# Attention scores as matmuls on 32 rows, the maxima of two heads in one instruction, exponentials one bank at a time

## The edit

`qz` and `kz` go, with the DMAs and the ScalarE copies that filled them. Every score matmul contracts over the head's own strip of 32 partitions of `stack` (24 rows, or 25 with the maximum). The PSUM banks are dealt out anew: two buffers of two banks for the maxima, two of one bank for the exponentials. One VectorE instruction takes the maxima of two heads (2 x 512 scores for each of 128 rows), eight a tile instead of sixteen; ScalarE takes sixteen exponentials of 512 columns a tile instead of eight of 1024. The value matmuls are called in four blocks as before, each after its four exponentials. The probabilities' layout, the waits' counts and the places in the turn follow. The feed-forwards use the same banks under other names.

```diff
         xn_v = sb("xn_v", [P, TILES * D])
-        qz = sb("qz", [P, NB, S], f32r)
-        kz = sb("kz", [P, NB, S], f32r)
...
         y_all = big[:, 4096:8192].rearrange("p (n k d) -> p n k d", n=TILES, k=2)
-        prob = big[:, :].rearrange("p (a b c s) -> p a b c s", a=2, b=NB, c=2)
+        prob = big[:, :].rearrange("p (c b s) -> p c b s", c=NC, b=NB)
...
 
-        S0 = ps("S0", [P, 512])
-        S1 = ps("S1", [P, 512])
-        ST0 = ps("ST0", [P, 1024])
-        ST1 = ps("ST1", [P, 1024])
+        S0 = ps("S0", [P, 1024])
+        S1 = ps("S1", [P, 1024])
+        ST0 = ps("ST0", [P, 512])
+        ST1 = ps("ST1", [P, 512])
         PVB = ps("PVB", [P, 512])
         MISC = ps("MISC", [P, 512])
         SB = [S0, S1]
         ST = [ST0, ST1]
-        gate_p = [S0[:, :], S1[:, :]]
-        up_p = [ST0[:, 0:512], ST0[:, 512:1024]]
-        hT_p = [ST1[:, 0:512], ST1[:, 512:1024]]
+        LT = [S0[:, 0:512], S1[:, 0:512]]
+        gate_p = [S0[:, 0:512], S1[:, 0:512]]
+        up_p = [S0[:, 512:1024], S1[:, 512:1024]]
+        hT_p = [ST0[:, :], ST1[:, :]]
         xg_p = PVB[:, 0:P]
...
 
-                wait(sp, a_st, n * 8 - 24 if not isinstance(n, int) or n >= 4 else 0)
+                wait(sp, a_st, n * 16 - 48 if not isinstance(n, int) or n >= 4 else 0)
...
-            def fill_qz(it, c, b):
-
-                n = tile_no(it, c)
-
-                wait(sp, a_s, n * 16 + NC * b - 12)
-                sp.dma_start(qz[32 * b:32 * b + KROWS, b, :].bitcast(f32), qk_hop[c % 2, 0, 32 * b:32 * b + KROWS, :])\
-                    .then_inc(a_qz[b], 16)
-
             def max_write(it, c):
...
                     pool.memset(stack[:, S:2 * S].bitcast(f32), 1.0).then_inc(init_ready, 1)
-                    pool.memset(qz[:, :, :].bitcast(f32), 0.0)
-                    pool.memset(kz[:, :, :].bitcast(f32), 0.0).then_inc(init_ready, 1)
+                    pool.memset(stack[:, 3072:4096].bitcast(f32), 0.0).then_inc(init_ready, 1)
                     for e in LO_POOL:
...
 
-                n, cp, b = tile_no(it, c), k // NB, k % NB
-                act.wait_ge(a_st, n * 8 + k + 1)
-
-                wait(act, a_pv, n * 2 + cp - 1)
-                act.activation(prob[:, cp, b, :, :].rearrange("p c s -> p (c s)"), ST[k % 2][:, :], ACT.Exp,
-                               scale=HD ** -0.5).then_inc(a_exp, 1)
-
-            def fill_kz(it, c, b):
-
-                n, r = tile_no(it, c), c % 4
-                act.wait_ge(a_stacked[r], quarter_no(it, c) * 16 + 16)
-
-                wait(act, a_st, n * 8 + b - 3)
-                rows = slice(32 * b, 32 * b + KROWS + 1)
-                act.activation(kz[rows, b, :], k_st(r)[rows, :].bitcast(f32), ACT.Copy).then_inc(a_kz, 1)
...
                     split_act(act, 1, 0)
-                for k in range(8):
-                    if k == 1 and ok(c + 1):
+                for k in range(16):
+                    if k == 2 and ok(c + 1):
                         negm(it, c + 1)
-                    if k == 6 and ok(c + 4):
+                    if k == 12 and ok(c + 4):
                         xa_evac(it, c + 4)
-                    if k == 7 and ok(c + 4):
+                    if k == 14 and ok(c + 4):
                         qk_evac(it, c + 4)
                     if ok(c):
                         exps(it, c, k)
-                    if k < 2 and ok(c):
-                        fill_kz(it, c, k + 2)
-                    if 4 <= k < 6 and ok(c + 1):
-                        fill_kz(it, c + 1, k - 4)
-                    if k == 1 and ok(c - 2):
+                    if k == 3 and ok(c - 2):
                         vals_hi(it, c - 2)
-                    if k == 2 and ok(c - 1):
+                    if k == 5 and ok(c - 1):
                         o_evac(it, c - 1)
-                    if k == 3 and ok(c - 2):
+                    if k == 7 and ok(c - 2):
                         op_evac(it, c - 2)
             for_turns(act, turn)
...
             def row_max(it, c, u):
                 n = tile_no(it, c)
-                dve.wait_ge(a_s, n * 16 + u + 1)
-                dve.tensor_reduce(mx[:, c % 2, u:u + 1], SB[u % 2][:, :], X, ALU.max).then_inc(a_max, 1)
+                dve.wait_ge(a_s, n * 8 + u + 1)
+                ch, pair = u // 2, u % 2
+                dve.tensor_reduce(mx[:, c % 2, :].rearrange("p (b c) -> p b c", b=NB)[:, 2 * pair:2 * pair + 2, ch],
+                                  SB[u % 2][:, :].rearrange("p (b t) -> p b t", b=2), X, ALU.max).then_inc(a_max, 1)
...
 
-                    dve.wait_ge(a_pv, 2 * TILES)
+                    dve.wait_ge(a_pv, NC * TILES)
                     norm_dve(dve, 1, 0)
                 for u in range(16):
-                    if ok(c + 2):
-                        row_max(it, c + 2, u)
+                    if u % 2 == 0 and ok(c + 2):
+                        row_max(it, c + 2, u // 2)
                     if u == 0 and ok(c - 2):
...
         def attention_pe(pe):
-            def cols(t, b, c=None):
-                t = t[:, b, :]
+            def head(t, b, rows, c=None):
+
+                t = t[BLK * b:BLK * b + rows, :]
                 return t if c is None else t[:, P * c:P * (c + 1)]
 
             def scores_for_max(it, c, u):
 
                 n, r = tile_no(it, c), c % 4
-                b, ch = u // NC, u % NC
-                if ch == 0:
-                    if b == 0:
-                        pe.wait_ge(a_stacked[r], quarter_no(it, c) * 16 + 16)
-                    pe.wait_ge(a_qz[b], n * 16 + 16)
-
-                wait(pe, a_max, n * 16 + u - 1)
-                pe.matmul(SB[u % 2][:, :], qz[:, b, P * ch:P * (ch + 1)], k_st(r), start=True, stop=True).then_inc(a_s, 1)
+                ch, pair = u // 2, u % 2
+                if u == 0:
+                    pe.wait_ge(a_stacked[r], quarter_no(it, c) * 16 + 16)
+
+                wait(pe, a_max, n * 8 + u - 1)
+                for h in range(2):
+                    b = 2 * pair + h
+                    ins = pe.matmul(SB[u % 2][:, 512 * h:512 * (h + 1)], head(q_st(r), b, KROWS, ch),
+                                    head(k_st(r), b, KROWS), start=True, stop=True)
+                ins.then_inc(a_s, 1)
 
             def scores(it, c, k):
 
                 n, r = tile_no(it, c), c % 4
-                cp, b = k // NB, k % NB
+                ch, b = k // NB, k % NB
                 if k == 0:
                     pe.wait_ge(a_mrow[r], quarter_no(it, c) * 64 + 64)
-                if cp == 0:
-                    pe.wait_ge(a_kz, n * NB + b + 1)
-                wait(pe, a_exp, n * 8 + k - 1)
-                for cc in range(2):
-                    ch = 2 * cp + cc
-                    ins = pe.matmul(ST[k % 2][:, 512 * cc:512 * (cc + 1)], kz[:, b, P * ch:P * (ch + 1)], q_st(r),
-                                    start=True, stop=True)
-                ins.then_inc(a_st, 1)
-
-            def values(it, c, cp, cc):
-
-                n = tile_no(it, c)
-                if cc == 0:
-                    pe.wait_ge(a_exp, n * 8 + 4 * cp + 4)
-                if cp == 0 and cc == 0:
+                wait(pe, a_exp, n * 16 + k - 1)
+                pe.matmul(ST[k % 2][:, :], head(k_st(r), b, KROWS + 1, ch), head(q_st(r), b, KROWS + 1),
+                          start=True, stop=True).then_inc(a_st, 1)
+
+            def values(it, c, ch):
+
+                n = tile_no(it, c)
+                pe.wait_ge(a_exp, n * 16 + NB * ch + NB)
+                if ch == 0:
                     pe.wait_ge(a_v, n + 1)
 
                     wait(pe, a_o, n)
                     wait(pe, a_oA, n - 1)
                 for b in range(NB):
-                    ins = pe.matmul(PVB[32 * b:32 * b + 32, :], v_st[:, c % 4, b, 2 * cp + cc, :], prob[:, cp, b, cc, :],
-                                    start=(cp == 0 and cc == 0), stop=(cp == 1 and cc == 1))
-                if cc == 1:
-                    ins.then_inc(a_pv, 1)
+                    ins = pe.matmul(PVB[32 * b:32 * b + 32, :], v_st[:, c % 4, b, ch, :], prob[:, ch, b, :],
+                                    start=(ch == 0), stop=(ch == NC - 1))
+                ins.then_inc(a_pv, 1)
 
             def max_t(it, c):
...
                     logits_pe(pe, 1, 0)
-                for k in range(8):
-                    if ok(c + 2):
-                        scores_for_max(it, c + 2, 2 * k)
-                    if k == 7 and ok(c + 4):
+                for k in range(16):
+                    if k % 2 == 0 and ok(c + 2):
+                        scores_for_max(it, c + 2, k // 2)
+                    if k == 15 and ok(c + 4):
                         qk(it, c + 4)
                     if ok(c):
                         scores(it, c, k)
-                    if ok(c + 2):
-                        scores_for_max(it, c + 2, 2 * k + 1)
-                    if k == 0 and ok(c + 1):
+                    if k == 1 and ok(c + 1):
                         max_t(it, c + 1)
-                    if k < 2 and ok(c - 1):
```

(69 more changed lines are left out.)

## The computation

```python
x = x + 0.5 * _L0_ffn_ref(_layernorm(x), ...)
x = x + _L0_attn_ref(_layernorm(x), Wqkv, bqkv, Wo, bo)
x = x + 0.5 * _L0_ffn_ref(_layernorm(x), ...)

# attention; qkv is reshaped straight to (B, H, S, 3 * hd)
qkv = x @ Wqkv.T + bqkv
qkv = qkv.reshape(B, H, S, 3 * hd)
q, k, v = jnp.split(qkv, 3, axis=-1)
scores = jnp.einsum('bhsd,bhtd->bhst', q, k) * (1.0 / math.sqrt(hd))
attn = jax.nn.softmax(scores, axis=-1)
vals = jnp.einsum('bhst,bhtd->bhsd', attn, v)
return vals.reshape(B, S, D) @ Wo.T + bo
```

## Where the time went without the edit

| | before |
|---|---|
| time, median of 3 | 675.0 us |
| span of the profiled execution | 674.1 us |
| TensorE busy (matmul / weight load) | 528.2 / 364.6 us |
| VectorE busy | 451.7 us |
| ScalarE busy | 359.5 us |
| GpSimd busy | 307.1 us |
| mean granted TensorE clock | 0.911 of full speed |

### Its profile

The page is one execution under the profiler, slowest core; times in us unless marked ns, Lnnn a source line. Parts: engine busy times, 40 slices in busy tenths (PEclk is TensorE's granted clock), DMA queues, the critical chain, the costliest instruction groups (busy, mean ns, idle before and its releaser), DMA issues.

```text
span 674.1 us, 12777 instructions
## 1 busy us (share of the span) xinstructions
PE 528.2 (78%) x3440; PEld 364.6 (54%) x3441; DVE 451.7 (67%) x979; ACT 359.5 (53%) x675; POOL 307.1 (46%) x658
## 2 busy tenths in 40 slices
PE   0601699999943899999999999998631599999960
PEld 0501588888842454445444544442331488888860
DVE  4699366666632888888888888881338466566645
ACT  1350355555521137888888888889410255555530
POOL 4373588888842112222222233111320478888840
PEclk9999999999985559999999999999855599999995
DMA  8660011111113343544455444410121011111106
GB/s 270 209 196 1 24 44 47 44 46 44 47 37 87 80 89 83 130 116 102 111 114 116 99 105 118 113 37 24 49 81 44 24 37 48 42 44 47 43 32 187
DMA packets 110375, 54.07 MB, mean 80 GB/s; under 512 B 72896, under 2 KB 96832, under 8 KB 110336
## 3 DMA queue, kind: packets, MB, share of 16 engines
q1 hardware_dynamic: 105216, 43.10, 25.3%
q0 software_dynamic: 5120, 10.50, 5.3%
HBM read 30.89 MB, written 22.68 MB: 79 GB/s over the span
## 4 chain that ended last, share of the span: by engine, by line
PE 52%; DVE 21%; issue 8%; POOL 8%; DMA 6%; ACT 3%; SPq 1%; POOLq 0%; DVEq 0%; ACTq 0%
PE S L1223 10%; PE PVB L1251 8%; PE MISC L1203 8%; DVE mx L1057 6%; PE ST L1236 4%; PE ST L1195 4%; POOL big L544 3%; PE S L1187 2%; PE S L1189 2%; PE ST L1189 2%; PE S L1188 2%; PE ST L1187 2%; PE ST L1188 2%; POOL y_tok L554 2%; DMA big<-x_tok,row_now 2%
## 5 line engine op out<-in xcount | busy, mean ns | idle before, releaser
L1057 DVE TENSOR_REDUCE mx<-S 128x1 f32<-128x512 f32 x256 | 170.9, 683 | 34.4 <-PE S L1223 32.6
L731 ACT ACTIVATE big<-ST 128x1024 f32<-128x1024 f32 x128 | 130.4, 1021 | 26.0 <-PE ST L1236 24.2
L1223 PE MATMUL S<-stack,qz 128*128 128x512 f32 x256 | 123.7, 491 | 8.1 <-DVE mx L1057 3.0
L1203 PE MATMUL MISC<-w_exp,stack 128*128 x640 | 95.8, 292 | 2.7 <-DVE big L1006 2.7
L997 DVE TENSOR_TENSOR big<-ST,big 128x512 f32<-128x512 f32 x80 | 55.3, 692 | 61.3 <-ACT big L703 46.1
L1223 PEld LDWEIGHTS S<-stack,qz 128*128 128x128 f32 x256 | 51.9, 204 | 78.5 <-DVE mx L1057 47.5
L544 POOL DMA_INDIRECT big<-x_tok,row_now x80 | 80.3, 1004 | 13.6 <-issue 13.6
L554 POOL DMA_INDIRECT y_tok<-big,row_now x80 | 79.9, 999 | 12.6 <-issue 9.7
L1203 PEld LDWEIGHTS MISC<-w_exp,stack 128*128 128x128 f32 x640 | 81.2, 189 | 3.5 <-issue 3.5
L1236 PE MATMUL ST<-stack,kz 128*128 128x512 f32 x256 | 82.5, 405 | 0.6 <-ACT big L731 0.2
L1000 DVE TENSOR_TENSOR stack<-ST,stack 128x512 fp32r<-128x512 f32 x80 | 55.4, 692 | 25.2 <-ACT stack L707 25.2
(11 more groups left out here) (164 smaller groups left out, 869.6 us busy)
## 6 DMA issues: line engine op xcount, KB each, us to landing
stack<-qk_hop SPq DMA_DIRECT2D x16, 512.0 KB, 4.0
qk_hop<-qk_hl SPq DMA_DIRECT2D x96, 64.0 KB, 2.0
big<-in_w_gate_up SPq DMA_DIRECT2D x8, 512.0 KB, 5.0
x_tok<-xn_v SPq DMA_DIRECT2D x4, 1024.0 KB, 6.8
att_hop<-o_sb SPq DMA_DIRECT2D x16, 256.0 KB, 4.2
qz<-qk_hop SPq DMA_DIRECT2D x64, 48.0 KB
big<-in_w_down SPq DMA_DIRECT2D x8, 256.0 KB, 5.4
yg<-y_tok SPq DMA_DIRECT2D x16, 128.0 KB, 2.2
```

The lines of the kernel that those rows point to most:

```text
L731: act.activation(prob[:, cp, b, :, :].rearrange("p c s -> p (c s)"), ST[k % 2][:, :], ACT.Exp, scale=HD ** -0.5).then_inc(a_exp, 1)
L1057: dve.tensor_reduce(mx[:, c % 2, u:u + 1], SB[u % 2][:, :], X, ALU.max).then_inc(a_max, 1)
L1203: ins = pe.matmul(y_p, src[:, r, P * k:P * (k + 1)], flat[:, ds(w_down + (2048 + 256 * k), 2 * D)], start=(k == 0 and part == 0), stop=(k ...
L1223: pe.matmul(SB[u % 2][:, :], qz[:, b, P * ch:P * (ch + 1)], k_st(r), start=True, stop=True).then_inc(a_s, 1)
```

## Expected

No engine was taken as full: VectorE, ScalarE and TensorE hold each other in step in attention. Saving 1.2 us a tile less 0.3 leaves 0.9 for 16 tiles, 14 us: 675 - 14 = 661 us, likely 645 to 688.

## On the chip

Run time went up by 20.3%.

The changed kernel takes 810.6 us (median of 4 runs, 809.4 to 812.8) beside 674.7 us for the kernel before: ratio 1.203, 95% interval 1.200 to 1.205. It is slower by 136 us. From the page of the kernel after: one of the rows of 40 slices, and the chain by engine, of its span of 809.3 us (a slice is 20.2 us).

The account below looks back on a forecast made before the run.

Parts of the forecast that it names:

- gain 0.9: Attention's steady part: 1.2 us saved per tile less 0.3 us taken back, for each of 16 tiles.
- the sum that led to 661 us: Attention: 0.9 us off each of 16 tiles, 14 us from 675, with nothing outside attention.
- the full clock of before: Attention's steady part: TensorE at 2.4 GHz, its 99% being modelled occupancy.
- the slow case: Attention: 32-row matmuls keep TensorE at 1.2 GHz; 18.7 us a tile instead of 14.96, about 735 us; slower had 0.26.
- VectorE's saving: Attention's maxima: eight of two banks instead of sixteen of one save about 1.2 us of 13.1 us per tile.
- The exponentials: ScalarE in attention: sixteen at about 0.59 us replace eight at 1.02 us, adding 1.3 us a tile.
- the 0.3 us set aside for shorter buffers: Attention, per tile: each exponentials' score buffer covers 0.6 us instead of 1.0, with value matmuls between refills.
- ScalarE's copies: Attention: four copies a tile into the padded key buffer, 0.625 us each, go, saving 2.5 us.
- matmuls on different strips overlap: TensorE in attention: of its 32 score matmuls a tile, pairs on different row strips may overlap; no separate saving given.
- little outside attention changed: Rest of the kernel: the forecast counted nothing outside attention.

## Looking back

### Why the prediction was wrong

The forecast was 661 us, 14 us faster; the kernel took 810.6 us, 136 us slower.

**The main cause is TensorE's clock.** With the score matmuls on 32 rows in the kernel before, and the fills of the padded buffers gone with that, the clock stood at 1.2 GHz through attention and the kernel took 799.6 us against 674.2. With the other parts of the change and the matmuls on 128 rows the clock was at 2.4 GHz and it took 711.0 us. A tile, one of sixteen that attention goes through, takes 24.9 us in the changed kernel instead of 14.9, and an unchanged block of value matmuls 1.93 us instead of 1.06. What the clock is worth shows in the changed kernel with two more 128-row matmuls ahead of each maximum, where the clock moved within one execution: 19.9 us a tile at the full clock, 32.9 us at half. The changed kernel should not take longer at the full clock than that one did with its added work, so by that run at least 5.0 of the 10.0 us lost on each tile are the clock's. An estimate of its full share: the added work cost 32.9 - 24.9 = 8.0 us a tile at half clock, hence about 4.0 at full, which would put the changed kernel at 15.9 us a tile at full clock and the clock's part at 9 us. By that estimate the change loses 1 us a tile even at the full clock, where the forecast had it gain 0.9. No run held the changed kernel itself at the full clock.

**The forecast named this and gave "slower" 0.26.** It saw that the clock was at half in attention's opening with TensorE occupied 94%, and described a stage that stays there. But the sum that led to 661 us kept the full clock of before for the steady part and put the loss of it at nothing, without a reason. That is the step that failed. The score matmuls that ran when the clock rose at 250 us were on 128 rows, though only 24 or 25 of those held anything but zeros; the change kept their number and not their rows. The rows alone don't decide it either: with half of the score matmuls on 32 rows the clock was full with the steps of before (723.0 us) and mostly at 0.5 to 0.6 with the new steps (821.7 to 840.5 us). Why stays open.

**The price of the slow case was too low.** The sum for it gave 18.7 us a tile and 735 us; measured were 24.9 us. It counted score and value matmuls only. Projections, transposes and the value projection are on TensorE too and also run at half speed, about 3.5 us a tile by their starts in the timeline (309.5 to 334.4 us), and with TensorE occupied 89% there are some 2.7 us of waits in a tile. Together they are the size of the difference.

**The terms at full clock had the wrong sum.** VectorE's saving was sized well: 1.1 us a tile with 1.22 us for each two-bank maximum, forecast 1.2. The exponentials were too: 0.596 us, forecast 0.59. In attention's opening, ahead of the first exponentials, a tile went from 14.6 to 12.2 us, with the clock at half in both kernels. In the steady part the 0.3 us set aside for shorter buffers was far too small: with 128-row matmuls and the full clock a tile took 17.7 us, 2.8 more than before. Of that 1.1 us was a wait that the forecast didn't look for, and that the changed kernel has too (8.3 us in seven tiles). The value block needs VectorE's last projection step; before, TensorE had the scores of three more maxima to go through between the scores ahead of that step and the block, and so found the step done; after the change it had none. With that one step moved ahead the tile took 16.65 us and the kernel 699.0 instead of 711.0 us. Of the 2.8 us, 1.7 remain. In them ScalarE waits 2.4 us a tile for scores, 1.5 before, and TensorE 0.4 us for copies whose place that experiment chose and not the change; they are not divided further.

**ScalarE's copies were not the limit.** The forecast counted 2.5 us a tile saved on ScalarE. In the kernel before with only the exponentials' matmuls on 32 rows those copies were gone and the clock was at full, and it took 723.0 us: TensorE was occupied all the time and ScalarE waited 5.9 us a tile for scores (48.8 us from 280 to 420 us). Passing from 128-row to 32-row matmuls and back held TensorE up by 0.38 us. What the copies' end is worth with all matmuls on one shape at the full clock, no run shows.

**What held:** matmuls on different strips overlap (a pair in 0.79 us at half clock, one alone also 0.79), and little outside attention changed (3.9 us less ahead of it, 1.6 more behind).

### What to carry to other kernels

Padding a contraction to 128 rows with zeros can be what keeps TensorE at its full clock: before it is taken out, read the granted clock in the stretch, and ask whether it would still rise; here the full clock was worth at least 5 us on a tile of 25. Before only some matmuls of an inner loop go to another shape, price the passages: with copies saved and the clock at full, a kernel whose inner loop went from 128-row to 32-row matmuls and back took 723.0 us instead of 674.2. When instructions are merged, recount for each wait how much work lies between its two ends in program order: a wait that had three instructions of slack before had none after, and that alone was 12 us.

### What the runs showed of the hardware

- The clock stood at 1.2 GHz with TensorE occupied 97% by 32-row and value matmuls, and at 2.4 GHz with it occupied 89% by 128-row and value matmuls. Matmuls on 128 rows weren't enough by themselves: in attention's opening of the kernel before, 128-row score matmuls had TensorE occupied 94% from 225 to 235 us and the clock was 1.2 GHz; it rose at 250 us, after the first exponentials' matmuls had started at 247 us.
- The clock isn't steady everywhere: with two 128-row matmuls added ahead of each maximum it was 1.0 at 320 us, 0.5 at 420 us and 1.0 again at 460 us, at the same work for each tile, and the four runs differed by 44 us. Kernels whose clock stayed put in attention's steady part repeated within 4.5 us.
- A change between a 128-row and a 32-row matmul at full clock delayed the next weight load by 0.3 to 0.4 us (0.43 us instead of 0.11, and 0.66 instead of 0.24); there and back cost TensorE 0.38 us (2.52 us instead of 2.14 from one value block to the next), what two 32-row matmuls between them cost by themselves included.
- Two matmuls of 512 columns at half clock: on two strips of 32 rows the next matmul, a 32-row one, started 0.59 us after the pair, on 128 rows 1.15 us after it.
